# Attention loop: transposes placed directly behind the scores, and the value products of two pairs of heads issued together in every second pair

## The chip, the cores and the metric

The kernel runs on one core of a Trainium2 chip. A core has five engines with instruction streams of their own: TensorE (PE in the profile, with its weight loads as PEld), VectorE (DVE), ScalarE (ACT), GpSimd (POOL) and SyncE (SP, which here issues DMAs). Each works through its own stream in order; between engines only semaphores order the work. The metric is the device time of one execution in microseconds. Before the change the median of three runs is 1335.85 us (1334.47 to 1339.63).

## The reference, cut to what matters

One decoder layer: a recurrent memory, then a cross-attention, then a mixture of experts, with a layer norm behind each. Only the cross-attention is touched. For each of 32 batch entries, with 8 heads of size 64, 256 queries and 256 keys:

```python
q = jnp.einsum('oc,bcn->bon', Wq, x)
kv = jnp.einsum('oc,bcm->bom', Wkv, context)
k, v = jnp.split(kv, 2, axis=1)
q, k, v = (split_heads(q), split_heads(k), split_heads(v))
sim = jnp.einsum('bhdi,bhdj->bhij', q, k)
attn = jax.nn.softmax(sim, axis=-1)
out = jnp.einsum('bhij,bhdj->bhid', attn, v)
out = jnp.transpose(out, (0, 1, 3, 2)).reshape(b, HIDDEN, -1)
return jnp.einsum('oc,bcn->bon', Wout, out) + bout[None, :, None]
```

## The kernel before

`cross_attention` handles two batch entries in one iteration of its loop, 16 iterations in all. The first and the last iteration are written out and the 14 between them are a hardware loop. An iteration has 16 slots, k = 0 to 15: slots 0 to 7 are the eight heads of the first entry (q = 0), slots 8 to 15 those of the second (q = 1), and hh = k mod 8 is the head. Every engine has a function `slot` that issues what it does in slot k, so the order on each engine is written out by hand. The engines run apart from each other, held only by semaphores whose counts grow with the iteration.

On TensorE the work comes in pairs of heads, at even k:

- **Scores** of heads k and k+1: twelve matmuls into two of the four PSUM banks psS (L1261). Each uses half of the array's rows, and the two heads of a pair run side by side.
- One piece of preparation into the single PSUM bank psF: at hh = 0 and 2 a piece of the values (`z_piece`, two matmuls, L1247), at hh = 4 and 6 a piece of the queries for the next entry (`y_piece`, four matmuls, L1236).
- **Transposes** of the attention weights of the pair t = k - 4 (TURN = 4), which were normalised meanwhile: 16 small matmuls into the banks psA (L1281). They need `norm_done`, which POOL raises when it has scaled a head, and `at_wait`, which says that DVE and ACT have both copied the transposes of the pair before (t - 2) out of psA. These two waits stand behind the scores, ahead of the preparation piece.
- At odd k, the **value products** of the pair a = k - 7 (ADD = 7): four matmuls, eight records in the trace, accumulated over the eight heads into psU (L1294).

The other engines, in the order in which their slot function issues:

- DVE in slot k: the row maxima of head k from psS (L1414); behind hh = 4 and 6 the low half of a query piece (`y_low`, L1408); in the slots k = 6 and 14 the read-out of psU into x, two instructions (L1424, L1427); the reciprocals of the sums of head k - 1 (L1431); at even k its half of the copy of the transposes of pair k - 4 (`turn_out`, L1305).
- ACT in slot k: at odd k the copy of a value piece (L1327) or the high half of a query piece (L1316) out of psF; the exponentials of head k with their sums (L1334, two activations and two reads of the accumulator); at even k its half of the copy of the transposes (L1341), behind the exponentials of head k.
- POOL in slot k: at hh = 0 and 3 the splitting of inputs of the next entry into high and low parts (L1354 to L1366); then the normalisation of head k (L1375), after the reciprocals of head k.

The chain of one head is thus: scores (PE), maximum (DVE), exponentials (ACT), reciprocals (DVE), normalisation (POOL), transposes (PE, two pairs later), copies (DVE and ACT), value products (PE).

Of the kernel before, what the change touches and what calls it, by code (L numbers as in the profile page):

```python
# [1085 lines left out]
HEADS, HD = 8, 64  # L1086
# [3 lines left out]
def cross_attention(nc, ctx, x1, dram, ident, preload):  # L1090
# [1 line left out]
    sb = lambda n, s: ctx.enter_context(nc.sbuf_tensor(n, s, F32))  # L1092
    sem = lambda n: ctx.enter_context(nc.semaphore(n))
    r = lambda ap: ap.bitcast(F32R)
    TURN, COPY, ADD = 4, 4, 7
    Z_AT, Y_AT = (0, 2), (4, 6)
    X_SPLIT, C_SPLIT = 0, 3
    RS_ = 4
    RE, RA = 8, 8
# [19 lines left out]
    Z = sb("Z", [P, 2, 2, HEADS * HD])  # L1119
    E = sb("E", [P, RE, 2, NKEY])  # L1120
    AT = sb("AT", [P, RA, 2, NKEY])
# [7 lines left out]
    psU = ps("psU", NKEY)  # L1129
# [30 lines left out]
    def at_wait(eng, it, k):  # L1160

        eng.wait_ge(at_dve, it * 8 + (k // 2 + 1))
        eng.wait_ge(at_act, it * 8 + (k // 2 + 1))

    def rows(x, b2):
        return x[64 * b2:64 * b2 + 64]

    with nc.Block() as block:
# [37 lines left out]
        @block.tensor  # L1206
        def _(pe):
            pe.wait_ge(w_in, 64)
            for i in range(4):
                mm = pe.transpose(psS[0][:, i * HD:(i + 1) * HD], WO[:, i * P:(i + 1) * P], ident[0:HD, 0:HD])  # L1210
            mm.then_inc(wprep_pe, 1)
            for half in range(2):
                for h in range(HEADS):
                    a = rows(WQ, h % 2)[:, h // 2, :]
                    mm = pe.matmul(rows(psM[h % 2], half)[:, h // 2 * HD:(h // 2 + 1) * HD], a, rows(WKV, h % 2)[:, h // 2, :],
                                   start=True, stop=True)
            mm.then_inc(wprep_pe, 1)
            pe.wait_ge(wot_ready, 1)
            for half in range(2):
                for h in range(HEADS):  # L1220
                    mm = pe.matmul(rows(psN[h % 2], half)[:, h // 2 * HD:(h // 2 + 1) * HD], rows(WKV, h % 2)[:, 4 + h // 2, :],
                                   rows(WOT, h % 2)[:, h // 2, :], start=True, stop=True)
            mm.then_inc(wprep_pe, 1)
            pe.wait_ge(wprep, 10)

            def y_piece(it, q, p, wait):

                if p == 0:
                    pe.wait_ge(x_split, it * 2 + (q + 1))
                    if wait:  # L1230
                        pe.wait_ge(z_ready, it * 4 + 2 * q)
                else:
                    pe.wait_ge(y_ready, it * 4 + (2 * q + 1))
                for d in range(2):
                    for n, x in enumerate((XH, XL)):
                        mm = pe.matmul(psF[:, d * NKEY:(d + 1) * NKEY], r(MS[:, (2 * p + d) * P:(2 * p + d + 1) * P]),  # L1236
                                       r(x[:, q, :]), start=n == 0, stop=n == 1)
                mm.then_inc(y_psum, 1)

            def z_piece(it, q, jb):  # L1240

                if jb == 0:
                    pe.wait_ge(y_ready, it * 4 + (2 * q + 2))
                else:
                    pe.wait_ge(z_ready, it * 4 + (2 * q + 1))
                for n, c in enumerate((CHI, CLO)):
                    mm = pe.matmul(psF[:, :], r(c[:, q, jb * P:(jb + 1) * P]), r(NS_[:, :]), start=n == 0, stop=n == 1)  # L1247
                mm.then_inc(z_psum, 1)

            def slot(it, k, first, last):  # L1250
                q, hh = divmod(k, 8)
                if k < 16 and hh % 2 == 0:

                    pe.wait_ge(c_split, it * 2 + (q + 1))
                    pe.wait_ge(y_ready, it * 4 + (2 * q + hh // 4 + 1))
                    if not first or k >= RS_:
                        pe.wait_ge(exp_done, it * 16 + (k - RS_ + 2))
                    for ib in range(2):
                        for n, (y, c) in enumerate(((YH, CHI), (YH, CLO), (YL, CHI))):
                            for d in range(2):  # L1260
                                mm = pe.matmul(psS[(k + d) % RS_][:, ib * NKEY:(ib + 1) * NKEY],  # L1261
                                               r(rows(y, d)[:, q, hh // 2, ib * P:(ib + 1) * P]), r(rows(c, d)[:, q, :]),
                                               start=n == 0, stop=n == 2)
                    mm.then_inc(sim_ready, 1)
                t = k - TURN
                if t % 2 == 0 and (not first or t >= 0) and t < 16:
                    pe.wait_ge(norm_done, it * 16 + (t + 2))
                    if not first or t >= 2:
                        at_wait(pe, it, t - 2)
                if k < 16 and hh % 2 == 0:  # L1270
                    if hh in Z_AT:
                        z_piece(it, q, Z_AT.index(hh))
                    if hh in Y_AT and not (last and q == 1):
                        y_piece(it + q, 1 - q, Y_AT.index(hh), True)
                if t % 2 == 0 and (not first or t >= 0) and t < 16:
                    for d in range(2):
                        for jb in range(2):
                            for ib in range(2):
                                for half in range(2):
                                    at = (4 * d + 2 * jb + ib) * HD  # L1280
                                    mm = pe.transpose(psA[half][:, at:at + HD], rows(E, half)[:, (t + d) % RE, ib, jb * P:(jb + 1) * P],  # L1281
                                                      rows(ident, half)[:, half * HD:(half + 1) * HD])
                    mm.then_inc(t_psum, 1)
                a = k - ADD
                if a % 2 == 0 and (not first or a >= 0) and a < 16:
                    at_wait(pe, it, a)
                    qa, ha = divmod(a, 8)
                    pe.wait_ge(z_ready, it * 4 + (2 * qa + 2))
                    if ha == 0 and (not first or qa >= 1):
                        pe.wait_ge(out_read, it * 2 + qa)  # L1290
                    for jb in range(2):
                        for d in range(2):
                            h = ha + d
                            mm = pe.matmul(rows(psU, d)[:, :], Z[:, qa % 2, jb, h * HD:(h + 1) * HD],  # L1294
                                           AT[:, (a + d) % RA, jb, :], start=ha == 0 and jb == 0, stop=ha == 6 and jb == 1)
                    mm.then_inc(av_done, 1)

            for p in range(2):
                y_piece(0, 0, p, False)
            run(pe, slot, ADD)  # L1300
# [83 lines left out]
        def _(dve):  # L1384
# [25 lines left out]
            def slot(it, k, first, last):  # L1410
                q, hh = divmod(k, 8)
                if k < 16:
                    dve.wait_ge(sim_ready, it * 8 + (k // 2 + 1))
                    dve.tensor_reduce(NM[:, k % RE, :], psS[k % RS_][:, :].rearrange("p (i j) -> p i j", i=2), AX.X,  # L1414
                                      ALU.max, negate=True).then_inc(max_ready, 1)
                    if hh - 1 in Y_AT and not (last and q == 1):
                        y_low(it + q, 1 - q, Y_AT.index(hh - 1))
                a = k - (ADD + 7)
                if a in (0, 8) or (a in (-8, -16) and not first):
                    qb = a // 8  # L1420
                    dve.wait_ge(av_done, it * 8 + (4 * qb + 4))
                    i = it if qb >= 0 else it - 1
                    xr = rows(x1, qb % 2)[:, bass.ds(i, 1), :].rearrange("p i d -> p (i d)")
                    dve.scalar_tensor_tensor(xr, psU[0:HD, :], bout[:, :], xr, ALU.add, ALU.add)\  # L1424
                       .then_inc(out_part, 1)
                    dve.wait_ge(out_part, it * 2 + (qb + 1))
                    dve.tensor_tensor(xr, xr, psU[HD:P, :], ALU.add).then_inc(out_read, 1)  # L1427
                t = k - 1
                if (not first or t >= 0) and t < 16:
                    dve.wait_ge(exp_done, it * 16 + (t + 1))  # L1430
                    dve.reciprocal(RI[:, t % RE, :], RS[:, t % RE, :]).then_inc(ri_ready, 1)  # L1431
                t = k - COPY
                if t % 2 == 0 and (not first or t >= 0) and t < 16:
                    if not first or t >= RA:
                        dve.wait_ge(av_done, it * 8 + (t - RA) // 2 + 1)
                    turn_out(dve, it, t, 0, at_dve, dve.tensor_copy)
# [492 lines left out]
```

## Time and profile before

| what | value |
|---|---|
| runs, median (lowest to highest) | 1335.85 us (1334.47 to 1339.63) |
| the profiled execution, its own time | 1338.96 us |
| its span, first to last instruction | 1337.2 us |
| PE busy over the span | 1114.1 us (83%) |
| DVE, ACT, POOL busy | 794.0, 573.5, 620.3 us |
| full TensorE clock without a break over the attention loop | 500.73 to 937.64 us of the span |

Times in the trace are microseconds from the start of the span, durations too unless marked ns. A row of the timeline gives the start, the duration, the engine, the line, the operation and the tiles (output <- inputs); [0.31 <-DVE YL L1408] at its end means that the engine stood idle for 0.31 us before it and that the DVE instruction of that line ended the wait. Durations run to the completion of an instruction; the next one of the same engine may start a little earlier, so distances are read from start to start. "PEclk" 1.00 is the full TensorE clock of 2.4 GHz, 0.50 is 1.2 GHz.

### The profile page before, as it was taken

Reading aid. Unit: us, or ns where it says so; the run is one execution under the profiler, and the core shown is the slowest. Engines: PE = TensorE matmul, PEld = TensorE weight load, DVE = VectorE, ACT = ScalarE, POOL = GpSimd, SP = SyncE. Lnnn points to the kernel's source line nnn. Section 1 sums busy time; section 2 is a strip of 40 time slices with the busy share of each in tenths; the row PEclk is TensorE's granted clock in tenths of the full one; section 3 lists DMA queues with packets and bytes.
Section 4 is the critical chain, followed back from the end, with each engine's and each line's share of the span. In section 5 each row is a group of like instructions: output and inputs, shape, how many; then the busy total and the mean of one; then the engine's idle time right before and its main releaser. Section 6 shows DMA issues by size and latency. Waiting matters only on the chain. (4 is left out here: it accounts for less than half of the span.)

```text
span 1337.2 us, 30726 instructions
## 1 busy us (share of the span) xinstructions
PE 1114.1 (83%) x11184; PEld 838.1 (63%) x11184; DVE 794.0 (59%) x1778; ACT 573.5 (43%) x1695; POOL 620.3 (46%) x820
## 2 busy tenths in 40 slices
PE   5993778888885649999999999998546999999994
PEld 3451556666662436666666666665545888888883
DVE  1377564445537557777777778777445444444445
ACT  1540111111100138888888888887411222222222
POOL 2133865656306227877778777876545100000000
PEclk8986575757655759999999999999557999999997
DMA  3000000000002030000000000000600000000001
GB/s 94 0 0 1 1 2 2 3 2 2 2 1 67 1 102 26 16 24 16 20 20 16 24 16 24 16 16 2 125 9 0 1 1 1 1 0 0 1 1 63
DMA packets 41678, 24.04 MB, mean 18 GB/s; under 512 B 22784, under 2 KB 41536, under 8 KB 41600
## 3 DMA queue, kind: packets, MB, share of 16 engines
q1 hardware_dynamic: 41600, 22.96, 6.5%
q8 instruction: 54, 0.88, 0.3%
q14 instruction: 24, 0.20, 0.0%
HBM read 16.66 MB, written 2.10 MB: 14 GB/s over the span
## 5 line engine op out<-in xcount | busy, mean ns | idle before, releaser
L1375 POOL TENSOR_TENSOR E<-E,RI 128x512 f32<-128x512 f32 x256 | 263.6, 1040 | 99.6 <-DVE RI L1431 99.2
L1294 PE MATMUL psU<-AT,Z 128*64 128x256 f32 x1024 | 138.7, 391 | 9.1 <-DVE x L1427 8.9
L1868 DVE TENSOR_TENSOR HT<-SG,e 128x512 f32<-128x512 f32 (+1 forms) x68 | 46.7, 687 | 157.3 <-PE e L1782 149.2
L1835 ACT ACTIVATE SG<-e 128x512 f32<-128x512 f32 (+1 forms) x68 | 40.7, 598 | 216.2 <-PE e L1782 216.2
L1457 POOL MEMSET ln3eps<- 128x1 f32 x1 | 0.1, 98 | 278.9 <-POOLq L1757 278.9
L1305 DVE COPY AT<-psA 128x512 f32<-128x512 f32 x128 | 88.5, 692 | 61.3 <-PE psA L1281 60.4
L1798 PE MATMUL e<-down_parts,HH 128*128 128x256 f32 (+1 forms) x544 | 108.9, 283 | 0.7 <-DVE HL L1847 0.7
L1782 PE MATMUL e<-XTH,UH 128*128 128x512 f32 (+1 forms) x256 | 102.0, 399 | 1.7 <-PEq L1580 1.6
L1782 PE MATMUL e<-XTH,UL 128*128 128x512 f32 (+1 forms) x256 | 101.0, 395 | 0.0
L1782 PE MATMUL e<-XTL,UH 128*128 128x512 f32 (+1 forms) x256 | 100.3, 392 | 0.0
L1281 PEld LDWEIGHTS psA<-ident,E 64*128 64x128 f32 x2048 | 73.6, 139 | 33.0 <-issue 23.1
L1798 PEld LDWEIGHTS e<-down_parts,HH 128*128 128x128 f32 (+1 forms) x544 | 89.2, 191 | 4.5 <-issue 1.1
L1281 PE MATMUL psA<-ident,E 64*128 64x64 f32 x2048 | 91.1, 229 | 0.9 <-POOL E L1375 0.8
L1294 PEld LDWEIGHTS psU<-AT,Z 128*64 128x64 f32 x1024 | 65.0, 136 | 35.8 <-issue 12.4
L718 PE MATMUL psE<-sqr,ones 128*128 128x32 f32 x128 | 36.7, 377 | 59.9 <-DVE sqr L819 59.8
L1798 PE MATMUL e<-down_parts,HL 128*128 128x256 f32 (+1 forms) x272 | 77.0, 283 | 0.0
L1341 ACT ACTIVATE AT<-psA 128x512 f32<-128x512 f32 x128 | 76.0, 594 | 1.8 <-PE psA L1281 1.7
L718 PEld LDWEIGHTS psE<-sqr,ones 128*128 128x128 f32 x128 | 28.5, 278 | 73.1 <-DVE sqr L819 72.3
L760 ACT ACTIVATE psE<-psE 128x32 f32<-128x32 f32 x64 | 11.7, 182 | 143.9 <-PE psE L718 143.8
L1334 ACT ACTIVATE E<-psS0x,NM 128x256 f32<-128x256 f32 x128 | 59.5, 469 | 21.5 <-DVE NM L1414 21.5
L1334 ACT ACTIVATE E<-psS2x,NM 128x256 f32<-128x256 f32 x128 | 59.5, 469 | 21.3 <-DVE NM L1414 21.3
L885 DVE TENSOR_TENSOR nxt<-X,psR 128x64 f32<-128x64 f32 x15 | 4.0, 270 | 102.8 <-PE psR L671 102.8
(330 smaller groups left out, 3400.9 us busy)
## 6 DMA issues: line engine op xcount, KB each, us to landing
x_tok<-in_x_dram SPq DMA_DIRECT2D x2, 2048.0 KB, 8.2
XX<-x SPq DMA_DIRECT2D x64, 64.0 KB, 2.0
CC<-in_ctx_dram SPq DMA_DIRECT2D x64, 64.0 KB, 2.1
up_raw<-in_L_ffn_w_up_dram SPq DMA_DIRECT2D x8, 512.0 KB, 4.7
down<-in_L_ffn_w_down_dram SPq DMA_DIRECT2D x1, 2048.0 KB, 8.7
out_dram<-x SPq DMA_DIRECT2D x4, 512.0 KB, 4.2
nm_w<-in_L_attn_nm_w_dram SPq DMA_DIRECT2D x2, 128.0 KB, 5.0
WKV<-in_L_xattn_Wkv_dram SPq DMA_DIRECT2D x1, 256.0 KB, 3.2
```

The costliest lines, as they stand in the source:

```text
L718: pe.matmul(psE[:, 0:NB], ones[:, :], sqr[:, :], start=True, stop=True).then_inc(err_ready, 1)
L760: act.activation(SUR, psE[:, 0:NB], ACT.Sigmoid, scale=1.0 / (1.0 + 1e-6)).then_inc(sur_ready, 1)
L1281: mm = pe.transpose(psA[half][:, at:at + HD], rows(E, half)[:, (t + d) % RE, ib, jb * P:(jb + 1) * P], rows(ident, half)[:, half * HD:(hal ...
L1294: mm = pe.matmul(rows(psU, d)[:, :], Z[:, qa % 2, jb, h * HD:(h + 1) * HD], AT[:, (a + d) % RA, jb, :], start=ha == 0 and jb == 0, stop=ha ...
L1305: copy(to, psA[half][:, :].rearrange("p (x i) -> p x i", i=HD)).then_inc(engine_sem, 1)
L1334: ex = act.activation(E[:, k % RE, ib, :], psS[k % RS_][:, ib * NKEY:(ib + 1) * NKEY], ACT.Exp, bias=NM[:, k % RE, ib:ib + 1], accum_out=R ...
L1341: turn_out(act, it, t, 1, at_act, lambda o, i: act.activation(o, i, ACT.Copy))
L1375: pool.tensor_tensor(E[:, k % RE, :, :], E[:, k % RE, :, :], RI[:, k % RE, :].unsqueeze(2).broadcast_to((P, 2, NKEY)), ALU.mult).then_inc( ...
L1782: mm = pe.matmul(bk[2 * (c % 2) + v][:, :], r(a), r(b), start=n == 0, stop=n == 3 * KD - 1)
L1798: mm = pe.matmul(bk[6 + i // 2][:, i % 2 * DM:(i % 2 + 1) * DM], r(h[0:rows(c), c % 3, i * P:(i + 1) * P]), r(down_part(w, c)), start=c == ...
L1835: act.activation(SG[0:rows(c), c % 2, :], bk[2 * (c % 2)][P - rows(c):P, :], ACT.Silu).then_inc(sg_ok, 1)
L1868: dve.tensor_tensor(h, SG[0:rows(c), c % 2, :], bk[2 * (c % 2) + (c < NC)][0:rows(c), :], ALU.mult)\
```

## The change

On TensorE alone the order of the instructions changes; no instruction is added or taken away, and the streams of the other engines stay as they were (DVE's constant for the slot of the psU read-out is renamed; its value is 14 as before).

- The transposes of pair k - 4 stand directly behind the scores of pair k, and the preparation piece behind the transposes.
- The waits of the transposes (`norm_done` and `at_wait`) are now ahead of the scores.
- The value products are issued at k = 1, 5, 9 and 13 only, for two pairs at once: a = k - 9 and a = k - 7 (ADD = 9). So slots come in a long pair (scores, transposes, preparation, value products twice) and a short pair (scores, transposes, preparation) by turns.

```diff
-    TURN, COPY, ADD = 4, 4, 7
+    TURN, COPY, ADD, OUT = 4, 4, 9, 14
...
             def slot(it, k, first, last):
                 q, hh = divmod(k, 8)
+                t = k - TURN
+                turn = t % 2 == 0 and (not first or t >= 0) and t < 16
+                if turn:
+                    pe.wait_ge(norm_done, it * 16 + (t + 2))
+                    if not first or t >= 2:
+                        at_wait(pe, it, t - 2)
                 if k < 16 and hh % 2 == 0:
...
                     mm.then_inc(sim_ready, 1)
-                t = k - TURN
-                if t % 2 == 0 and (not first or t >= 0) and t < 16:
-                    pe.wait_ge(norm_done, it * 16 + (t + 2))
-                    if not first or t >= 2:
-                        at_wait(pe, it, t - 2)
-                if k < 16 and hh % 2 == 0:
-                    if hh in Z_AT:
-                        z_piece(it, q, Z_AT.index(hh))
-                    if hh in Y_AT and not (last and q == 1):
-                        y_piece(it + q, 1 - q, Y_AT.index(hh), True)
-                if t % 2 == 0 and (not first or t >= 0) and t < 16:
+                if turn:
                     for d in range(2):
...
                     mm.then_inc(t_psum, 1)
-                a = k - ADD
-                if a % 2 == 0 and (not first or a >= 0) and a < 16:
-                    at_wait(pe, it, a)
-                    qa, ha = divmod(a, 8)
-                    pe.wait_ge(z_ready, it * 4 + (2 * qa + 2))
-                    if ha == 0 and (not first or qa >= 1):
-                        pe.wait_ge(out_read, it * 2 + qa)
...
+                if k < 16:
+                    if hh in Z_AT:
+                        z_piece(it, q, Z_AT.index(hh))
+                    if hh in Y_AT and not (last and q == 1):
+                        y_piece(it + q, 1 - q, Y_AT.index(hh), True)
+                if (k - ADD) % 4 == 0 and (not first or k >= ADD) and k - ADD < 16:
+                    for a in (k - ADD, k - ADD + 2):
+                        at_wait(pe, it, a)
+                        qa, ha = divmod(a, 8)
+                        if ha == 0:
+                            pe.wait_ge(z_ready, it * 4 + (2 * qa + 2))
+                            if not first or qa >= 1:
+                                pe.wait_ge(out_read, it * 2 + qa)
...
-                a = k - (ADD + 7)
+                a = k - OUT
```

The first place is on TensorE in the loop, from the last scores of pair k = 2 to the first of pair k = 4; psF is the preparation, psA the transposes, psU the value products, and the names in brackets are the semaphores waited for (attention_ready is `norm_done`; turned_by_act and turned_by_dve are the two copies of `at_wait`). Before:

```order
L1261 MATMUL psS2x<-CHI,YL 128x256
L1261 MATMUL psS3x<-CHI,YL 128x256
L1162 REGISTER_ALU [waits attention_ready]
L1247 MATMUL psF<-NS_,CHI 128x512 [waits z_ready,turned_by_act,turned_by_dve]
L1247 MATMUL psF<-NS_,CLO 128x512
L1281 MATMUL psA<-ident,E 128x64 x16
L1294 MATMUL psU<-AT,Z 64x256 [waits z_ready,turned_by_act,turned_by_dve]
L1294 MATMUL psU<-AT,Z 64x256 x3
L1257 REGISTER_ALU [waits y_ready,ctx_halves_ready]
L1261 MATMUL psS0x<-CHI,YH 128x256 [waits exponentials_ready]
```

The same place after the change, which is the end of a short pair:

```order
L1267 MATMUL psS2x<-CHI,YL 128x256
L1267 MATMUL psS3x<-CHI,YL 128x256
L1277 MATMUL psA<-ident,E 128x64 x16
L1247 MATMUL psF<-NS_,CHI 128x512 [waits z_ready]
L1247 MATMUL psF<-NS_,CLO 128x512
L1255 REGISTER_ALU
L1267 MATMUL psS0x<-CHI,YH 128x256 [waits ctx_halves_ready,y_ready,turned_by_act,exponentials_ready,turned_by_dve,attention_ready]
L1267 MATMUL psS1x<-CHI,YH 128x256
```

The transposes moved up to the scores, the value products left this place, and the next scores now carry the waits for the two copies and for the normalisation.

The second place is on TensorE in the loop, from the transposes of slot k = 6 to the scores of slot k = 8 before the change:

```order
L1281 MATMUL psA<-ident,E 128x64 x16
L1294 MATMUL psU<-AT,Z 64x256 [waits z_ready,outputs_read,turned_by_act,turned_by_dve]
L1294 MATMUL psU<-AT,Z 64x256 x3
L1257 REGISTER_ALU [waits y_ready,ctx_halves_ready]
L1261 MATMUL psS0x<-CHI,YH 128x256 [waits exponentials_ready]
```

After the change the product that waits for the read-out of psU (outputs_read) stands one pair later, in slot 9, and two pairs' products follow each other:

```order
L1277 MATMUL psA<-ident,E 128x64 x16
L1243 REGISTER_ALU
L1247 MATMUL psF<-NS_,CHI 128x512 [waits y_ready]
L1247 MATMUL psF<-NS_,CLO 128x512
L1296 MATMUL psU<-AT,Z 64x256 [waits z_ready,outputs_read,turned_by_act,turned_by_dve]
L1296 MATMUL psU<-AT,Z 64x256 x3
L1296 MATMUL psU<-AT,Z 64x256 [waits turned_by_act,turned_by_dve]
L1296 MATMUL psU<-AT,Z 64x256 x3
L1255 REGISTER_ALU
L1162 REGISTER_ALU [waits attention_ready]
L1267 MATMUL psS2x<-CHI,YH 128x256 [waits y_ready,ctx_halves_ready,exponentials_ready,turned_by_act,turned_by_dve]
```

This is a long pair: the two value products stand between the preparation piece and the scores that wait.

## Rows read from the trace of the kernel before

**Rows 1.** The page, part 2: busy tenths and granted clock in 40 slices.
```profile
PE   5993778888885649999999999998546999999994
PEclk8986575757655759999999999999557999999997
```
**Rows 2.** Busy us (and count) of PE, PEld, DVE, ACT, POOL; PEclk, DMA, GB/s.
```profile
711.35:738.74 27.39, 26.19 (x314) 18.18 (x312) 21.16 (x49) 23.84 (x81) 21.52 (x25) 1.00 0.07 19
```
**Rows 3.** Timeline of PE in that iteration: start, duration, engine, line, operation.
```profile
711.35 0.38 PE L1261 MATMUL psS0x<-CHI,YH 64*128 64x256 f32 x1
...
712.26 0.50 PE L1247 MATMUL psF<-NS_,CHI 128*128 128x512 f32 x1
...
712.92 0.71 PE L1281 MATMUL psA<-ident,E 64*128 64x64 f32 x16
713.56 1.08 PE L1294 MATMUL psU<-AT,Z 128*64 128x256 f32 x8
714.57 0.39 PE L1261 MATMUL psS2x<-CHI,YH 64*128 64x256 f32 x1
...
722.33 0.39 PE L1236 MATMUL psF<-XH,MS 128*128 128x256 f32 x1 [0.31 <-DVE YL L1408]
...
724.05 1.08 PE L1294 MATMUL psU<-AT,Z 128*64 128x256 f32 x8 [0.34 <-DVE x L1427]
725.06 0.38 PE L1261 MATMUL psS0x<-CHI,YH 64*128 64x256 f32 x1
...
738.74 0.38 PE L1261 MATMUL psS0x<-CHI,YH 64*128 64x256 f32 x1
```
**Rows 4.** Timeline of PE in the last iteration, without preparation pieces, and its tail.
```profile
923.43 0.38 PE L1261 MATMUL psS0x<-CHI,YH 64*128 64x256 f32 x1
...
924.25 0.65 PE L1281 MATMUL psA<-ident,E 64*128 64x64 f32 x16
924.83 1.08 PE L1294 MATMUL psU<-AT,Z 128*64 128x256 f32 x8
925.84 0.38 PE L1261 MATMUL psS2x<-CHI,YH 64*128 64x256 f32 x1
...
932.86 2.01 PE L1294 MATMUL psU<-AT,Z 128*64 128x256 f32 x16
```
**Rows 5.** Timeline of all engines: from the scores of pair 10 to ACT's copy.
```profile
701.00 0.38 PE L1261 MATMUL psS2x<-CHI,YH 64*128 64x256 f32 x1
...
702.02 0.69 DVE L1414 TENSOR_REDUCE NM<-psS2x 128x2 f32<-128x512 f32 x1 [0.49 <-PE psS3x L1261]
...
702.74 0.47 ACT L1334 ACTIVATE E<-psS2x,NM 128x256 f32<-128x256 f32 x1 [0.24 <-DVE NM L1414]
...
703.65 0.59 ACT L1341 ACTIVATE AT<-psA 128x512 f32<-128x512 f32 x1
```
**Rows 6.** Timeline of DVE and POOL in slot 6, in the iteration of rows 3.
```profile
721.58 0.69 DVE L1408 TENSOR_TENSOR YL<-psF,YH 128x512 fp32r<-128x512 f32 x1
...
722.26 0.67 DVE L1414 TENSOR_REDUCE NM<-psS2x 128x2 f32<-128x512 f32 x1
...
722.97 0.48 DVE L1424 SCALAR_TENSOR_TENSOR x<-psU,bout,x 64x256 f32 x1
...
723.93 0.17 DVE L1431 RECIPROCAL RI<-RS 128x2 f32<-128x2 f32 x1
...
724.18 1.04 POOL L1375 TENSOR_TENSOR E<-E,RI 128x512 f32<-128x512 f32 x1 [0.71 <-DVE RI L1431]
```
**Rows 7.** The same two ends in slot 14 of the iteration before.
```profile
708.68 0.67 DVE L1414 TENSOR_REDUCE NM<-psS2x 128x2 f32<-128x512 f32 x1
...
710.34 1.04 POOL L1375 TENSOR_TENSOR E<-E,RI 128x512 f32<-128x512 f32 x1 [0.46 <-DVE RI L1431]
```
**Rows 8.** Busy time by stretch, columns as in rows 2: loop's first waits, its tail.
```profile
502.30:503.60 1.30, 0.02 (x1) 0.05 (x1) 1.30 (x4) 1.06 (x4) 0.17 (x2) 1.00 0.21 51
927.00:933.00 6.00, 4.14 (x66) 2.75 (x65) 3.57 (x9) 3.60 (x14) 3.71 (x4) 1.00 0.00 0
```

More of the change, by code:

```diff
@@ L1283, in slot @@
                     mm.then_inc(t_psum, 1)
-                a = k - ADD
-                if a % 2 == 0 and (not first or a >= 0) and a < 16:
-                    at_wait(pe, it, a)
-                    qa, ha = divmod(a, 8)
-                    pe.wait_ge(z_ready, it * 4 + (2 * qa + 2))
-                    if ha == 0 and (not first or qa >= 1):
-                        pe.wait_ge(out_read, it * 2 + qa)
[L1291 to L1296, printed above, removed]
+                if k < 16:
[11 more added lines that the diff above has]
+                                pe.wait_ge(out_read, it * 2 + qa)
+                        for jb in range(2):
+                            for d in range(2):
+                                h = ha + d
+                                mm = pe.matmul(rows(psU, d)[:, :], Z[:, qa % 2, jb, h * HD:(h + 1) * HD],
+                                               AT[:, (a + d) % RA, jb, :], start=ha == 0 and jb == 0, stop=ha == 6 and jb == 1)
+                        mm.then_inc(av_done, 1)
             for p in range(2):
```

## Prediction

> **What bounds the kernel now.** First the page's slices: in those of the attention loop PE is busy 9 tenths or more at the full clock, so this stage hangs on TensorE [rows 1]. Then one iteration of the loop by itself, from the scores of slot 0 to the next scores of slot 0: 27.39 us, of which PE is busy for 26.19, ACT 23.84, POOL 21.52, DVE 21.16 [rows 2]. Nobody else is far off, which matters below: a PE that got faster would soon meet them. Last the timeline of PE [rows 3]. A pair of heads reads there as scores 0.91 us (711.35 to the preparation piece at 712.26), preparation 0.66 (to 712.92), transposes 0.64 (to 713.56), value products 1.01 (to the next scores at 714.57), 3.22 in all. Eight of them are 25.8; the rest of the 27.39 is small waits: the second query piece waits 0.31 for DVE's low half, and the first value product of an entry waits 0.34 for the read-out of psU. In short, PE is the bound because its waits are placed where they have long been met.
>
> **What the change takes off PE.** Scores and transposes both use half of the array's rows. In the last iteration, where no query piece is made, they already stand in a row: 923.43 to 924.25 to 924.83, that is 0.82 + 0.58 = 1.40, then value products of 1.01 [rows 4]. With the preparation between them the same two cost 0.91 + 0.64 = 1.55. So each pair saves 0.15 on PE. Two value products in a row stand at the end of the tail: 2.01 against 1.08 for one [rows 3, 4], so the second adds 0.93, which may hold a little wait. The bounds are 1.01 (nothing saved) and 0.86 (0.15 saved, as where the scores meet the transposes). I take 0.89, so 1.90 for both. A long pair is then 0.82 + 0.58 + 0.66 + 1.90 = 3.96, a short pair 0.82 + 0.58 + 0.66 = 2.06: two pairs 6.02 instead of 6.44. The waits for DVE's low half and for the read-out also go: the query piece now comes 0.58 later, behind the transposes, and the value product that needs psU stands two slots later.
>
> The Trainium skill speaks for this part too (TensorEngine Tiling (Array Packing), Key Properties): a change of the tiling mode drains TensorE. Per two pairs such changes fall from eight to five, and the 0.15 of [rows 3, 4] agrees with it; by that rule alone the loop would be some 0.45 per two pairs shorter, which is the first rival's direction.
>
> **What the change puts on the path.** The scores of pair k now stand behind two waits that used to stand behind them: for the copies of the transposes that the pair before issued, and for the normalisation of the heads up to k - 3. PE runs in order. While scores wait, the transposes, preparation and value products behind them wait too, and DVE's maxima and all that follows from them start later by as much. So this wait is not absorbed: it sits in a ring. What must be asked is how soon after scores k the scores k + 2 may start.
>
> The copies. ACT copies the transposes in slot k behind the exponentials of head k, and these need the scores of that very pair. [rows 5] gives the chain without gaps: scores at 701.00, DVE's maximum at 702.02, the exponentials at 702.74, the copy at 703.65, done at 704.24. That is 3.24 after the scores began; both DVE and ACT stood idle before their first step, so nothing shortens it. PE's wake-up is 0.06 (the low half ends at 722.27, PE starts at 722.33) [rows 3, 6]. I take 3.29 to 3.30 for scores to scores, at the least. Before the change this cost nothing, as the next user of the copies stood 3.22 + 0.91 later at the earliest. Behind a long pair (3.96) the copies are also done in time. Behind a short pair (2.06) PE stands still for 1.23.
>
> The normalisation. In slots 6 and 14 DVE puts the read-out of psU between the maximum and the reciprocals of the head before; that head is the one that scores k = 8 and k = 0 now wait for. Slot 6: maximum at 722.26, read-out at 722.97, reciprocals at 723.93, normalisation 724.18 to 725.22, so 2.96 from maximum to end [rows 6]. Slot 14: 708.68 to 711.38, so 2.70 [rows 7]. The maximum starts 1.02 after the scores [rows 5], and PE wakes 0.06 later: scores to scores 4.04 and 3.78. Both fall behind short pairs too, since value products are issued at k = 1, 5, 9 and 13, that is behind the pairs at 0, 4, 8 and 12. PE stands for 1.98 and 1.72. In the other pairs the normalisation is done while the long pair runs, or before the copy.
>
> **The sum.** An iteration is four long pairs, two short ones bound by the copy and two bound by the normalisation: 4 x 3.96 + 2 x 3.29 + 4.04 + 3.78 = 30.24, against 27.39: 2.85 more. PE's own work is 24.1 of it, its waits 6.16. The first pass holds its transposes back until slot 4 and has waits of its own at either order, and I count it as half; the fourteen loop passes and the last one count whole: 15.5 x 2.85 = 44.2. Nothing outside the loop moves. The profiled execution took 1338.96, some 3 above the median; on the median it is 1335.85 + 44.2 = 1380.
>
> Bounds. Low: second value product at 0.86 and the extra 0.26 of slot 6 off the path: 4 x 3.93 + 6.58 + 7.56 = 29.86, 2.47 more, 1374. High: neither merge saves anything (1.55 + 0.66 + 2.02 = 4.23 a long pair) and 4.04 at both normalisations: 16.92 + 6.58 + 8.08 = 31.58, 4.19 more, 1401.
>
> **The rivals.**
>
> 1. Faster: the copies and the normalisation are there before the short pair has ended, and only PE's own work counts: 4 x 6.02 = 24.08 instead of 27.39, 3.31 x 15.5 = 51 less, 1285; ACT's 23.84 [rows 2] would just let it. For it: the saved 0.15 is seen, PE is the busiest engine, and its waits now are short. Against it: the copy would have to end within 2.06 of the scores on which it hangs through maximum and exponentials, and [rows 5] shows 3.24 with idle engines. It decides if that chain is under 2.06. I give it 6 in 100.
> 2. No change: the waits eat just what is saved. Then the four short pairs must average 27.39 / 4 - 3.96 = 2.89, so the copy would have to come 0.4 sooner than in [rows 5] and the normalisation 0.9 to 1.15 sooner. No row shows that: 5 in 100.
> 3. Slower by more, through the clock. PE would stand still twice in each half iteration, and be busy for 24.1 of 30.24, 80% instead of 96%. Elsewhere the page shows the granted clock at half in slices where PE is busy 7 or 8 tenths [rows 1]. If the clock fell to 1.2 GHz for a tenth of the loop, PE's part of the path (the long pairs and the scores of the short ones, about two thirds of the time) would double there: 0.1 x 0.67 x 470 = 31 on top, 1411. Against it: at the loop's start PE stood for 1.28 of 1.30 and in its tail it was busy for 4.14 of 6.00, both at a clock of 1.00 [rows 8]. 9 in 100.
>
> **How the numbers follow.** The forecast has 80 in 100, the rivals 6, 5 and 9. The range goes over the bounds of the forecast and a little below, for a first and last pass that count less: 1368 to 1401, which holds nearly all of the forecast's share and a little of the third rival's. About 0.5% (6.7 us) is what a measurement of this kernel can tell from no change. Slower is forecast and third rival, 0.89; same is 0.05, faster 0.06.
>
> **What would show it.** In the trace after: distances between the scores of successive pairs in the rhythm 3.96, 3.29, 3.96, 4.04 (or 3.78), an iteration of some 30.2; PE idle ahead of scores for about 95 us over the loop (15.5 x 6.16), some 38 of it ended by ACT's copy and 57 by POOL's normalisation; DVE and ACT with more idle time ended by scores; no idle time any more ahead of query pieces and value products; clock 1.00 throughout. Wrong would be an iteration near 24 to 25 without such waits, waits ended by something else (DVE's copies, the low halves, the input splits of POOL), long pairs above 4.2, or a clock of 0.50 inside the loop.

## The result, and the profile after

The changed kernel takes 1427.66 us (median; 1424.88 to 1444.70) against 1335.82 before: ratio 1.071, 95% interval 1.066 to 1.075. Slower was forecast, but by 44 us; it is 92. The measured time lies 27 us above the range of 1368 to 1401.

The page's part 2, to be held against [rows 1], and one group of its part 5:

```profile
PE   6993787887856488778888778887752999999994
PEclk8895565667558589988899999999876999999997
...
L1267 PE MATMUL psS0x<-CHI,YH 64*128 64x256 f32 x128 | 50.6, 395 | 106.6 <-POOL E L1377 89.1
```

In the attention loop PE's digits went from 9 to 7 and 8, and the scores of every second pair (psS0x) now have 106.6 us of idle time ahead of them. The digits of the clock are no longer all 9 there. The stretches of two half iterations, columns as in [rows 2]:

```profile
743.26:746.67 3.41, 3.24 (x30) 2.84 (x30) 2.09 (x7) 1.85 (x8) 1.75 (x2) 0.50 0.00 0
746.67:760.33 13.66, 10.31 (x127) 7.53 (x127) 8.65 (x21) 10.19 (x35) 9.11 (x11) 1.00 0.07 19
760.33:763.74 3.41, 3.40 (x30) 2.82 (x30) 1.97 (x6) 1.64 (x8) 1.91 (x2) 0.50 0.00 0
760.34:794.47 34.13, 27.16 (x312) 20.71 (x313) 20.96 (x49) 23.49 (x81) 21.70 (x24) 0.90 0.06 15
```

The last row is an iteration: 34.13 us instead of 27.39 [rows 2]. The others show that once in every half iteration PE is granted 1.2 GHz (0.50) instead of 2.4. The timeline of PE over one half iteration, from pair 8 to pair 0, tells what stands there [rows 3]:

```profile
743.43 0.55 PE L1267 MATMUL psS0x<-CHI,YH 64*128 64x256 f32 x1 [2.21 <-POOL E L1377]
...
744.85 1.08 PE L1277 MATMUL psA<-ident,E 64*128 64x64 f32 x16
745.86 0.79 PE L1247 MATMUL psF<-NS_,CHI 128*128 128x512 f32 x1
...
746.88 1.95 PE L1296 MATMUL psU<-AT,Z 128*64 128x256 f32 x16
748.76 0.38 PE L1267 MATMUL psS2x<-CHI,YH 64*128 64x256 f32 x1
...
752.12 0.35 PE L1267 MATMUL psS0x<-CHI,YH 64*128 64x256 f32 x1 [1.22 <-ACT AT L1343]
...
754.19 1.95 PE L1296 MATMUL psU<-AT,Z 128*64 128x256 f32 x16
756.07 0.38 PE L1267 MATMUL psS2x<-CHI,YH 64*128 64x256 f32 x1
...
760.34 0.55 PE L1267 MATMUL psS0x<-CHI,YH 64*128 64x256 f32 x1 [2.15 <-POOL E L1377]
```

The rhythm of the scores is 5.33, 3.36, 3.95, 4.27 (in the other half 5.40, 3.54, 3.95, 4.33), where 3.96, 3.29, 3.96 and 3.78 or 4.04 were forecast. The long pair at full clock is right to 0.01. The short pairs wait for ACT's copy and POOL's normalisation, as forecast, a little longer. Part 5 puts more down to POOL (89.1) than the 57 forecast, but it names one releaser for each wait. At the end of the 3.54, in pair 4, it names the normalisation:

```profile
767.61 1.04 POOL L1377 TENSOR_TENSOR E<-E,RI 128x512 f32<-128x512 f32 x1 [1.32 <-DVE RI L1433]
768.49 0.59 ACT L1343 ACTIVATE AT<-psA 128x512 f32<-128x512 f32 x1
769.29 0.35 PE L1267 MATMUL psS0x<-CHI,YH 64*128 64x256 f32 x1 [1.40 <-POOL E L1377]
```

The normalisation had ended 0.64 before these scores and ACT's copy 0.21 before them, so this wait too was the copy's. What no term of the sum has is the 5.33: behind the stall of 2.2 us the clock has fallen, and scores, transposes and preparation (743.43 to 746.88, 3.45) take 1.39 longer than their 2.06, two thirds as long again.

Why the short pairs wait longer than the ring: the normalisation that ends the last wait, and the reciprocals ahead of it, in the same stretch:

```profile
758.53 0.15 DVE L1433 RECIPROCAL RI<-RS 128x2 f32<-128x2 f32 x1
```
```profile
758.76 1.04 POOL L1377 TENSOR_TENSOR E<-E,RI 128x512 f32<-128x512 f32 x1 [0.99 <-DVE RI L1433]
```

It ends at 759.80, and the scores start at 760.34, 0.54 later and not 0.06. In the last pass, which is written out and has the same waits in the same order, the scores start 0.05 behind the normalisation, and the distances are 3.79 and 4.06 instead of 4.27 and 4.33.

Loop and rest apart, from the first scores to the last value product, by the view of single lines (first and last start). Before, then after:

```profile
L1261 PE MATMUL psS0x<-CHI,YH x128: 273/382/582, 492.6 to 923.9; 64*128 64x256 f32 x128
L1294 PE MATMUL psU<-AT,Z x1024: 378/380/432, 504.9 to 934.5; 128*64 128x256 f32 x171
```
```profile
L1267 PE MATMUL psS0x<-CHI,YH x128: 275/380/579, 489.3 to 1025.0; 64*128 64x256 f32 x128
L1296 PE MATMUL psU<-AT,Z x1024: 379/379/689, 507.5 to 1038.0; 128*64 128x256 f32 x171
```

The loop went from 441.9 to 548.7, 107 more. Ahead of it 3 were gained; behind it the span has 388.1 left instead of 402.7, so 15 came back there. That stage has 128 matmuls of the experts' gate early on (e<-gate, L1639 and L1641). Before and after, these by the view of stretches:

```profile
957.80:985.10 27.30, 27.27 (x128) 27.08 (x128) 0.00 (x0) 4.60 (x7) 9.43 (x8) 0.51 0.46 99
```
```profile
1061.00:1075.80 14.80, 14.51 (x128) 14.37 (x128) 0.04 (x1) 4.93 (x9) 9.54 (x8) 1.00 1.04 196
```

The same matmuls ran at half clock before and at full clock after, 12.8 less of PE's time; no line of them changed. Over the traces of all kernels this stage took 388 in two (the changed kernel's among them) and 398 to 403 in the others, so loops are compared by the time of the loop wherever totals differ by less than 15. It need not be the loop's doing: the changed kernel's own four runs are 1424.9, 1427.5, 1427.8 and 1444.7 us, of which only the third was traced.

### The profile page after: what moved, and what is told of

Read it like the earlier page. It is cut to its first block and busy times, and to the rows that moved or that the text cites. A ratio compares the mean times of both kernels' runs of the same rounds, so it can differ in the third digit from the quotient of the medians.

```text
span 1426.1 us, 30773 instructions
## 1 busy us (share of the span) xinstructions
PE 1115.4 (78%) x11184; PEld 862.4 (60%) x11184; DVE 790.5 (55%) x1778; ACT 567.9 (40%) x1695; POOL 624.6 (44%) x820
## 5 line engine op out<-in xcount | busy, mean ns | idle before, releaser
L1377 POOL TENSOR_TENSOR E<-E,RI 128x512 f32<-128x512 f32 x256 | 266.5, 1041 | 202.0 <-DVE RI L1433 201.6
L1267 PE MATMUL psS0x<-CHI,YH 64*128 64x256 f32 x128 | 50.6, 395 | 106.6 <-POOL E L1377 89.1
L1296 PE MATMUL psU<-AT,Z 128*64 128x256 f32 x1024 | 126.7, 390 | 0.0
L1267 PEld LDWEIGHTS psS0x<-CHI,YH 64*128 64x128 f32 x128 | 30.9, 241 | 125.7 <-DVE AT L1307 56.0
L1277 PE MATMUL psA<-ident,E 64*128 64x64 f32 x2048 | 99.6, 245 | 2.3 <-POOL E L1377 2.3
L1296 PEld LDWEIGHTS psU<-AT,Z 128*64 128x64 f32 x1024 | 68.7, 139 | 50.7 <-issue 10.2
L1277 PEld LDWEIGHTS psA<-ident,E 64*128 64x128 f32 x2048 | 94.4, 159 | 3.2 <-POOL E L1377 2.5
L1416 DVE TENSOR_REDUCE NM<-psS2x 128x2 f32<-128x512 f32 x64 | 44.3, 692 | 92.8 <-PE psS3x L1267 92.8
L1800 PEld LDWEIGHTS e<-down_parts,HH 128*128 128x128 f32 (+1 forms) x544 | 89.1, 191 | 4.6 <-issue 1.1
L1416 DVE TENSOR_REDUCE NM<-psS0x 128x2 f32<-128x512 f32 x64 | 44.3, 692 | 82.5 <-PE psS1x L1267 82.5
```

Of the source, the lines that this page charges most:

```text
L1377: pool.tensor_tensor(E[:, k % RE, :, :], E[:, k % RE, :, :], RI[:, k % RE, :].unsqueeze(2).broadcast_to((P, 2, NKEY)), ALU.mult).then_inc( ...
L1800: mm = pe.matmul(bk[6 + i // 2][:, i % 2 * DM:(i % 2 + 1) * DM], r(h[0:rows(c), c % 3, i * P:(i + 1) * P]), r(down_part(w, c)), start=c == ...
```

## The experiments

Theory A was formed from the trace after: the loss of 107 has three terms, the ring of the prediction, the fall of the clock that its stalls bring, and a late release of the waits. Rivals stand in the expectations. "Loop" is the first scores to the last value product; before 441.9, after 548.7. Totals are medians of all runs of a kernel; loop, iteration and clock are those of the one run that was traced. A fall is a stretch at half clock that begins in the loop.

| kernel | total, us | ratio to before (95%) | loop | iteration | full clock in the loop |
|---|---|---|---|---|---|
| after | 1427.7 | 1.066 to 1.075 | 548.7 | 34.13 | 31 falls |
| unread matmuls in all short pairs | 1395.3 | 1.039 to 1.046 | 503.5 | 31.31 | yes |
| ... in pairs 6, 14 | 1383.8 | 1.032 to 1.041 | 504.2 | 31.32 | yes |
| ... in pairs 2, 10 | 1428.9 | 1.066 to 1.071 | 543.4 | 34.16 | 29 falls |
| ... two only, in 6, 14 | 1422.4 | 1.063 to 1.071 | 527.2 | 31.3 to 34.5 | 17 falls |
| late wait last | 1428.5 | 1.067 to 1.072 | 536.1 | 32.2 to 33.9 | 28 falls |
| late wait last, unread matmuls | 1381.2 | 1.025 to 1.038 | 494.6 | 30.69 | yes, after one fall in the first pass |
| waits back, paired | 1353.2 | 1.007 to 1.014 | 458.2 | 28.5 | yes |
| waits ahead, single | 1352.1 | 1.008 to 1.013 | 472.4 | 29.24 | yes |
| waits back, single | 1322.9 | 0.985 to 0.993 | 431.0 | 26.71 | yes |
| pairing alone | 1394.4 | 1.037 to 1.046 | 498.9 | 29.9 to 33.1 | 12 falls |
| read-out earlier | 1330.1 | 0.994 to 0.997 | 434.7 | 27.0 | yes |

**More work to hold the clock.** Behind the preparation piece of short pairs:

```diff
+                if k in (2, 6, 10, 14):
+                    pe.wait_ge(exp_done, it * 16 + k)
+                    for n in range(5):
+                        pe.matmul(psS[(k + 2) % RS_][:, :], r(MS[:, 0:P]), r(NS_[:, :]), start=True, stop=True)
```

> The changed kernel with MORE work: in each short pair five matmuls of 128x512 that nobody reads, 1.07 us, put behind the preparation piece, where PE stands still for 1.2 to 2.2 us. Theory A (the stalls let the clock fall once per half iteration; the half-speed stretch costs 5.40 instead of 3.95 in the pair behind): the clock stays at 1.00, the pair at 3.95, an iteration of 31.2 to 31.6 instead of 34.1, total 1375 to 1400. Rival D (the half clock is only seen beside the loss, the pair is slow through something else): no change, or up to 10 us slower, 1428 to 1440.

```profile
704.00 1.30 PE L1288 MATMUL psS0x<-NS_,MS 128*128 128x512 f32 x5
706.31 0.35 PE L1267 MATMUL psS0x<-CHI,YH 64*128 64x256 f32 x1 [1.01 <-POOL E L1381]
...
710.25 0.38 PE L1267 MATMUL psS2x<-CHI,YH 64*128 64x256 f32 x1
```

With 320 matmuls more the kernel is 32 us faster. The pair behind the stall is 3.94 (706.31 to 710.25) instead of 5.33, the other three distances are unchanged to 0.06. Theory A holds on the clock, rival D is out. Loop: 548.7 - 503.5 = 45 us were the clock's.

**Which stall.** The same lines with `k in (6, 14)`, with `k in (2, 10)`, and with `range(2)` in 6 and 14.

> The changed kernel with the five unread matmuls only in the short pairs 6 and 14, whose stall (2.2 us, ended by the normalisation) stands directly ahead of the pair that runs at half clock. Theory A1 (that long stall is what the clock falls on): the clock stays at 1.00 as with filling in all four short pairs, iteration 31.3, total 1390 to 1400. Theory A2 (all idle time of the loop counts together): falls remain, iteration over 32.5, total 1410 or more.

> The changed kernel with the five unread matmuls only in the short pairs 2 and 10, whose stall is 1.2 us and is ended by ACT's copy. Theory A1: the clock falls once per half iteration as in the changed kernel, iteration 34.1, total 1422 to 1432. Theory A2: as much gained as with the filling in pairs 6 and 14, total under 1410.

> The changed kernel with two unread matmuls (0.43 us) instead of five in the short pairs 6 and 14 alone: the stall ahead of the next scores is still 1.7 to 1.8 us. Theory A1 in its sharp form (only a stall of about 2 us lets the clock fall): clock held, iteration 31.3, 1380 to 1400. If what counts is how much PE does around the stall: some falls remain, total 1400 to 1428.

Each loop's clock by the view of stretches, in this order:

```profile
510.00:990.00 480.00, 408.97 (x4953) 306.41 (x4953) 317.53 (x736) 360.66 (x1231) 331.56 (x366) 1.00 0.06 16
```
```profile
508.50:539.90 31.40, 26.58 (x323) 20.20 (x324) 20.93 (x49) 23.72 (x82) 21.64 (x24) 1.00 0.07 19
545.00:1030.00 485.00, 420.17 (x4593) 319.76 (x4591) 297.34 (x682) 333.15 (x1138) 306.40 (x339) 0.90 0.05 14
```
```profile
545.00:1010.00 465.00, 380.58 (x4478) 282.05 (x4474) 294.26 (x678) 331.46 (x1131) 304.31 (x336) 0.94 0.06 15
```

Filling the long stalls alone holds the clock, with PE busy 409 of 480 (85%); filling the others alone does not, although PE is as busy there before the first fall, at 540.30 (26.58 of 31.40, 85%; the 420 of 485 behind it count matmuls that the half clock lengthened). So PE's mean busy share doesn't decide it; which stall is filled does, and theory A2 is out. The sharp form of theory A1 missed, though: with two matmuls in it the long stall is 1.75 at most, and 17 falls of 31 remain. How long a stall has to be is not settled: where the longest of an iteration is 1.4 or less, no fall comes once the loop is running; at 1.75 and 1.79 (pairing alone, below) there are 17 and 12 falls, at 2.0 (late wait last) 28, at 2.2 29 and 31. The kernel filled in 6 and 14 has the iteration expected, but its total lies 6 below the expected range: the stage behind the loop took 388 in its trace, against 403 with all four filled.

**The late release.** Waits still ahead of the scores, those long met first:

```diff
-                if turn:
-                    pe.wait_ge(norm_done, it * 16 + (t + 2))
-                    if not first or t >= 2:
-                        at_wait(pe, it, t - 2)
...
                         pe.wait_ge(exp_done, it * 16 + (k - RS_ + 2))
+                    if turn:
+                        turn_waits()
```

`turn_waits` tests the copies and then the normalisation in pairs 0 and 8, in the others the normalisation first.

> The changed kernel with the same waits ahead of the scores, but in another order: those long met (inputs, query pieces, exponentials) first, and the one that is met last (normalisation in pairs 0 and 8, copies in the others) at the end. In the trace after, scores start 0.54 behind the end of the normalisation (759.80 to 760.34), in the unrolled last pass they follow 3.79 and 4.06 behind the scores before instead of 4.27 and 4.33. Theory A (PE's sequencer still has to compute and test the other counts when the late one arrives): pairs ended by the normalisation 3.8 to 4.1, iteration 0.5 to 1.0 shorter where the clock lets it, total 1410 to 1422. Rival E (it is the way of the semaphore from POOL or the step of the clock): no change, 1424 to 1430.

> Both at once: the unread matmuls in all four short pairs and the order of the waits with the late one last. Theory A: with the clock held and the late release gone only the ring of the prediction is left (3.96, 3.29, 3.96, 3.78 to 4.04), iteration 30.2 to 30.8 instead of 34.1, total 1374 to 1388. Rival E: as with the filling alone, iteration 31.3, 1392 to 1398.

The kernel with both, the normalisation ahead of pair 0 and the scores behind it, then PE from pair 10 to 12:

```profile
735.77 1.04 POOL L1389 TENSOR_TENSOR E<-E,RI 128x512 f32<-128x512 f32 x1 [1.01 <-DVE RI L1445]
...
736.96 0.35 PE L1273 MATMUL psS0x<-CHI,YH 64*128 64x256 f32 x1 [0.58 <-POOL E L1389]
...
756.40 0.38 PE L1273 MATMUL psS2x<-CHI,YH 64*128 64x256 f32 x1
...
758.37 1.32 PE L1296 MATMUL psS0x<-NS_,MS 128*128 128x512 f32 x5
759.80 0.35 PE L1273 MATMUL psS0x<-CHI,YH 64*128 64x256 f32 x1
```

The scores start 0.15 behind the end of the normalisation, where they started 0.54 behind it. Both kernels have 4.14 or 4.15 and 3.90 where after has 4.33 and 4.27, and 3.40 and 3.47 for 3.36 and 3.54. Where the clock is held that is an iteration of 30.69 instead of 31.31, loop 494.6 instead of 503.5: 9 us were the late release. With the falls left in, the total missed the expectation: the loop is 13 shorter, but the stage behind it 10 longer (398.3), so 1428.5 is no change. That total alone would speak for rival E; the distances and the kernel with both, inside theory A's range, speak against it. With both removed the total is 1381.2, next to the prediction's sum of 1380. That it comes so near is partly luck: the loop is 52.7 longer than before and not 44, and the four runs spread from 1372.5 to 1389.2.

**The two edits apart.** `turn_waits` ahead of the last two of the twelve score matmuls, one of each head; and the value products one pair at a time with ADD = 7, as before.

```diff
+                                if turn and (ib, n, d) == (1, 2, 0):
+                                    turn_waits()
                                 mm = pe.matmul(psS[(k + d) % RS_][:, ib * NKEY:(ib + 1) * NKEY],
```

> The changed kernel with one thing undone: the two waits of the transposes (normalisation, copies) stand ahead of the last of the twelve score matmuls again, not ahead of the first; transposes behind scores and paired value products stay. Theory A (the place of the waits makes the loss: the scores of a pair hang on copies and normalisation that hang on the scores of the pair before, PE then stands still, the clock falls and the wait is released late): scores run on, an iteration of 27.1 to 27.6 us, no clock fall in the loop, total 1330 to 1342. Rival B (pairing the value products is what costs, wherever the waits stand): the iteration stays over 31, total 1390 or more.

> The changed kernel with the other thing undone: value products one pair at a time, in every pair (a = k - 7), waits still ahead of the scores, transposes behind the scores. Theory A: every pair now lasts about 3.1 on PE by itself (0.82 + 0.58 + 0.66 + 1.01), so the copies (3.3 after the scores) hold each pair for only 0.3 and the normalisation for 0.7 to 1.0; an iteration of 27.7 to 28.7, stalls too short for the clock to fall, total 1340 to 1358. Rival B: as before the change or faster, below 1336. Rival C (waits ahead of the scores cost the same in any arrangement): 1400 or more.

> Transposes behind the scores alone: waits ahead of the last score matmul, value products one pair at a time. Theory A: only the saving of 0.15 a pair is left (scores and transposes share the array's tiling), less a longer wait for the read-out of psU (0.85 instead of 0.3, twice an iteration); iteration 26.4 to 26.9 instead of 27.39, total 1322 to 1330, the fastest of all. Rival C (the transposes behind the scores cost by themselves): 1340 or more.

Waits back and paired, timeline of PE:

```profile
703.26 0.38 PE L1269 MATMUL psS0x<-CHI,YH 64*128 64x256 f32 x1
...
705.43 0.35 PE L1269 MATMUL psS0x<-CHI,YL 64*128 64x256 f32 x1 [1.31 <-POOL E L1381]
...
705.62 0.68 PE L1281 MATMUL psA<-ident,E 64*128 64x64 f32 x16
```

Waits back and single:

```profile
736.14 0.38 PE L1269 MATMUL psS0x<-CHI,YH 64*128 64x256 f32 x1
...
739.22 0.38 PE L1269 MATMUL psS2x<-CHI,YH 64*128 64x256 f32 x1
...
742.38 1.08 PE L1299 MATMUL psU<-AT,Z 128*64 128x256 f32 x8 [0.83 <-DVE x L1432]
```

With single products the waits ahead cost 472.4 - 431.0 = 41 us of the loop, with paired ones 548.7 - 458.2 = 90.5; pairing costs 27 with the waits back and 76 with the waits ahead. Together the edits cost 118, which is 49 more than the two apart (41 + 27); 45 of the 49 are the clock's, so at full clock the two costs come near to adding up. The paired kernel with waits back missed its expectation by 11 us, with an iteration of 28.5 instead of 27.1 to 27.6: its transposes stand 2.36 behind the scores (703.26 to 705.62), not 0.82, as the last two score matmuls wait with them, 1.31 for the normalisation, and the maxima behind that. Single products with waits ahead missed on the iteration, 29.24 instead of 27.7 to 28.7, with the late release still in (0.54 behind the normalisation ahead of pair 0); the total is inside its range, though its traced run, the longest of five, took 1368.9. Rival B is out in both kernels, and rival C in both its forms: the transposes behind the scores by themselves bring the pair to 3.08 (736.14 to 739.22) where it was 3.22 [rows 3], and the kernel under the one before, ratio 0.989. That is near the 0.15 of the prediction. The Trainium skill says that a change of the tiling mode drains TensorE (TensorEngine Tiling (Array Packing), Key Properties). The trace agrees, with 0.14 for one change less in a pair.

**Pairing alone.** The kernel before with the paired value products.

> The kernel before with only the value products paired (a = k - 9 and k - 7 at every fourth slot); waits and preparation stand as before the change, ahead of the transposes and behind the scores. Theory A: the short pair is too short for the chain from scores to copy and normalisation here too, but the wait stands 0.9 later, behind the scores, so it costs less: iteration 28.5 to 30, stalls under 1.5 us, no or few clock falls, total 1355 to 1385. Rival B2 (pairing is harmless as long as the waits stand behind the scores): 1325 to 1340.

```profile
701.94 0.38 PE L1261 MATMUL psS0x<-CHI,YH 64*128 64x256 f32 x1
...
704.28 0.50 PE L1247 MATMUL psF<-NS_,CHI 128*128 128x512 f32 x1 [1.36 <-DVE YL L1409]
...
705.90 3.19 PE L1295 MATMUL psU<-AT,Z 128*64 128x256 f32 x16
```

The total is 9 above the expected range and the iteration over 30 in most passes, with 12 falls in the loop; the value products of 3.19 instead of 1.95 stand in one. Here the piece behind the scores of pair 0 waits for the low half of the query piece of the pair before, which a short pair leaves no time for, and not for the copy or the normalisation as theory A had it. Rival B2 is out.

**Past both.** From "waits back, single": DVE's read-out of psU ahead of `y_low` in slots 5 and 13 (the constant is shown; `y_low` moves behind the read-out).

```diff
-    TURN, COPY, ADD, OUT = 4, 4, 7, 14
+    TURN, COPY, ADD, OUT = 4, 4, 7, 13
```

> A version meant to beat both: the transposes alone behind the scores, single value products, waits ahead of the last score matmul (as in the run with single value products and waits back), and DVE's read-out of psU one slot earlier, between the maximum and the low half of the query piece of slots 5 and 13, where DVE stood idle for 0.64 us. The first value product of an entry waited 0.83 there. Theory A: that wait goes down to 0.1 to 0.4, iteration 25.6 to 26.3 instead of 26.71, total 1308 to 1318. Rival: the low half, 0.3 to 0.5 later, holds the second query piece and scores instead: no gain, 1320 to 1326.

```profile
739.93 0.48 DVE L1427 SCALAR_TENSOR_TENSOR x<-psU,bout,x 64x256 f32 x1 [0.30 <-PE psU L1299]
...
740.90 0.69 DVE L1413 TENSOR_TENSOR YL<-psF,YH 128x512 fp32r<-128x512 f32 x1
```

The wait of 0.83 is gone, and the two pairs that had it went from 4.18 and 4.04 to 3.65 and 3.62. But DVE now waits 0.30 for the value products, and the low half starts 1.95 behind the maxima of its slot instead of 1.32. The other six pairs went from 3.08 to between 3.18 and 3.41: 7 us slower than without it. The rival held in its direction, 4 us above its range; "waits back, single" stays the fastest.

## Why the prediction was wrong, step by step

- **Direction and the ring's mechanism: right.** Scores hang on the copy and the normalisation of the pair before, behind the short pairs alone; the rhythm shows it, and undoing either edit takes 74 us and more away.
- **The work of PE: right.** Long pair 3.96 against 3.95, S and T in a row 0.15 cheaper, no waits left ahead of query pieces and value products.
- **The ring's distances: a little low.** Copy 3.29 against 3.36 and 3.54, normalisation 3.78 and 4.04 against 4.27 and 4.33. The step "PE's wake-up is 0.06" failed. Inside the loop, with three to five further waits behind the late one, it was up to 0.54; with the late one last it was 0.15. Put in order, the waits leave 30.69 an iteration against the forecast 30.24. Size: 9 us for the order, and 52.7 (494.6 - 441.9) instead of 44 for the ring; the first pass, counted half at 1.4, cost 3.05 there (27.05 to 30.10).
- **The clock: the step that failed.** It stood as the third rival with 9 in 100, priced at 31 for a tenth of the loop at half clock, and the forecast said "clock 1.00 throughout", so that the sum had nothing for it. Measured were two stretches of 3.41 at half clock in an iteration of 34.13, a fifth of the loop, and 45 us. The price came near by luck, from two errors that offset each other: half the share of the loop (0.1 for 0.2), and a loss of 0.67 for each microsecond at half clock where 45.2 over 31 falls of 3.41 is 0.43. The chance was too low. The evidence against it was two stretches in which PE stood still once at full clock [rows 8]; the stall of the loop is longer (2.2 against 1.3) and comes every half iteration.
- **Nothing outside the loop moves: wrong by 15 us** in the other sense in the traced run, through the clock of the stage behind it, and by 3 ahead of it.

The sum: ring 52.7, late release 8.9, clock 45.2, with the clock's taken off first, make the loop's 106.8 (with the falls left in, the order of the waits is worth 13); less 15 behind and 3 ahead of it is 89, the difference of the spans (1426.1 - 1337.2).

## What to carry to other kernels

A wait moved ahead of an instruction whose own result the awaited work needs makes a ring: price it from the start of that instruction to the end of the chain, and compare it with the shortest distance between two of them, not the mean. Here the ring cost 41 us at even distances already; making them uneven cost 27 by itself, and only with both did the clock fall as well, for 45. Where a forecast puts a stall of some 2 us into every round of a loop that ran at full clock without one, the clock belongs in the likeliest case, and a filler matmul tests it cheaply. Of several waits ahead of one instruction, put the one that is met last at the end.

## What the runs showed of the hardware that was not expected

- 320 matmuls of no use made the kernel 32 us faster, and 160 of them in the right place hold the clock as well as 320.
- In the changed kernel half iteration and fall of the clock keep step: from the second pass on there is one fall in each half iteration, near the end of the long stall, and a last one in the loop's tail, 31 in all.
- In the loop the scores started 0.54 us behind the late event where other waits stood behind it, and 0.15 where it was the last. In the written-out last pass, with other waits behind it too, it was 0.05; why the loop differs is not shown.
